# Attention and routing of a gated block: small VectorE work placed on GpSimd, ScalarE and TensorE

## What was changed

- GpSimd takes the layernorm product of each batch's input, the product of source and mask, the third bf16 part, the sums of slots and of tiles' tables, the row scale of the second layernorm, and the expert weights. The weights come from one comparison of slots with the eight kept ones on VectorE, a product and a tree of sums on GpSimd.
- ScalarE takes the first and second bf16 part, the hidden rows (as a scale and a bias), and the copy of the transposed maxima.
- TensorE adds the biases of the projections by a matmul of one row with the mask's row. The maxima are split into their parts ahead of the transpose, on 32 columns, and transposed as bf16.
- The choice of groups uses the eight-largest and replace instructions in place of comparisons of all pairs.
- The order changes too. TensorE does the tokens' transposes, the first two score units and the projections of the next batches ahead of the first transposed scores. The slots of batch b - 2 are taken, scattered and kept in period b, a period later than before. The fills of GpSimd start behind the inputs of the third batch, and the fill of the results stands ahead of the last scatters. The hidden rows have two buffers.

Lines of the diff that carry it; buffers, semaphore names and the packing of the biases on the host are left out:

```diff
-                sp.wait_ge(S["split_ready"], b)
-                sp.nop(nofuse=True)
-                sp.wait_ge(S["v_proj"], b)
+                sp.wait_ge(S["xn_ready"], b)
...
+            def inputs(b):
+                pool.wait_ge(S["src_in"], 16 * (b + 1))
+                pool.wait_ge(S["mask_in"], 16 * (b + 1))
+                if b:
+                    pool.wait_ge(S["v_proj"], b)
+                scale(xn[:, :], xall[:, b, :], mv1[:, b, 0:1], rsq[:, b:b + 1], ALU.subtract, ALU.mult)
+                mul(srcm[:, :], src[:, :], mrow[:, :], ALU.mult)
+                nc.gpsimd.tensor_copy(mk[:, :], mrow[0:1, :]).then_inc(S["xn_ready"], 1)
+            def last_part(b):
+                pool.wait_ge(S["p1_ready"], b + 1)
+                add(parts[:, :, 2, :], qkr[:, :, :], parts[:, :, 1, :], ALU.subtract).then_inc(S["split_ready"], 1)
+            def row_scale(b):
+                pool.wait_ge(S["mv2_ready"], b + 1)
+                chain.step(scale(ve2[:, :], mv2[:, 1:2], EPS, None, ALU.add))
+                chain.step(add(rs2[:, :], ve2[:, :], powc[:, 0:1], ALU.pow))
+                scale(nm2[:, :], mv2[:, 0:1], rs2[:, :], -1.0, ALU.mult, ALU.mult).then_inc(S["rs2_ready"], 1)
+            def slot_sums(b):
+                pool.wait_ge(S["counted"], b + 1)
+                if b:
+                    pool.wait_ge(S["match_ready"], b)
+                chain.step(scale(nbase[:, :], cums[:, :], -1.0, float(P), ALU.add, ALU.mult))
+                chain.step(add(nbase[:, :], nbase[:, :], lim[:, :], ALU.subtract))
+                chain.step(add(dif[:, :], nbase[:, :], base[:, :], ALU.subtract))
+                chain.step(mul(over[:, :], over[:, :], dif[:, :], ALU.mult))
+                chain.step(add(rank[:, :], rank[:, :], base[:, :], ALU.add))
+                chain.step(add(rank[:, :], rank[:, :], over[:, :], ALU.add))
+                mul(slot[:, :], rank[:, :], Mb[:, :], ALU.mult).then_inc(S["slot_ready"], 1)
+                mul(wsel[:, :], sc[:, :], Mb[:, :], ALU.mult)
+            def keep_tiles(b):
+                chain.step(mul(dif[:, :], dif[:, :], new[:, :], ALU.mult))
+                chain.step(add(base[:, :], base[:, :], dif[:, :], ALU.add))
+                chain.step(scale(newp[:, :], new[:, :], float(P), None, ALU.mult))
+                add(lim[:, :], lim[:, :], newp[:, :], ALU.add).then_inc(S["tables_kept"], 1)
+            def weights(b):
+                pool.wait_ge(S["match_ready"], b + 1)
+                chain.step(mul(match[:, :, :], match[:, :, :], wsel[:, :].unsqueeze(1).broadcast_to([P, TOP, E]), ALU.mult))
+                for n in (32, 16, 8, 4, 2):
+                    chain.step(add(match[:, :, 0:n], match[:, :, 0:n], match[:, :, n:2 * n], ALU.add))
+                chain.step(add(w8[:, :], match[:, :, 0], match[:, :, 1], ALU.add))
+                chain.step(add(wtmp[:, 0:4], w8[:, 0:4], w8[:, 4:8], ALU.add))
+                chain.step(add(wtmp[:, 0:2], wtmp[:, 0:2], wtmp[:, 2:4], ALU.add))
+                chain.step(add(wsum[:, :], wtmp[:, 0:1], wtmp[:, 1:2], ALU.add))
+                chain.step(scale(wsum[:, :], wsum[:, :], 1e-20, None, ALU.add))
+                chain.step(add(wsum[:, :], wsum[:, :], minus[:, :], ALU.pow))
+                scale(wall[:, b, :], w8[:, :], wsum[:, :], SCALE, ALU.mult, ALU.mult).then_inc(S["weights_ready"], 1)
+            def take_index(b):
+                pool.wait_ge(S["idx_ready"], b + 1)
+                pool.wait_ge(S["filled"], min(b + 1, B - 1) * FILL_SIGNAL + FILL_FIRST)
+                chain.step(add(slotp[:, :], slots8[:, :], zeros[:, 0:TOP], ALU.add))
+                if b:
+                    pool.wait_ge(S["scattered"], 16 * TOP * b)
+                chain.step(nc.gpsimd.tensor_copy(idx[:, :], slotp[:, :]))
+            def scatter(b, first, last):
+                for k in range(first, last):
+                    pool.indirect_dma_start(tok_rows, bass.IndirectOffsetOnAxis(idx[:, k:k + 1], 0), h[:, b % 2, :],
+                                            None).then_inc(S["scattered"], 16)
+            inputs(0)
+            last_part(0)
+            inputs(1)
+            last_part(1)
+            inputs(2)
+            pool.wait_ge(S["stacked"], STACK)
             fill_rows(0, E + NBUF)
-            def tail(b):
...
-                pool.sem_clear(S["idx_copied"])
+            fill_rows(E + NBUF, FILL_ROWS)
             for b in range(B):
-                fill_rows(b * FILL_ROWS + E + NBUF, FILL_ROWS)
-                tail(b)
+                if b >= 2:
+                    take_index(b - 2)
+                    scatter(b - 2, 0, 3)
+                if b:
+                    row_scale(b - 1)
+                if b >= 2:
+                    scatter(b - 2, 3, TOP)
+                    keep_tiles(b - 2)
+                if b + 2 < B:
+                    last_part(b + 2)
+                if b + 3 < B:
+                    inputs(b + 3)
+                if b >= 2:
+                    weights(b - 2)
+                if b:
+                    fill_rows(b * FILL_ROWS + E + NBUF, FILL_ROWS)
                 fill_results(b)
+                if b:
+                    slot_sums(b - 1)
+            take_index(B - 2)
+            scatter(B - 2, 0, 3)
+            row_scale(B - 1)
+            scatter(B - 2, 3, TOP)
+            keep_tiles(B - 2)
+            weights(B - 2)
+            slot_sums(B - 1)
+            take_index(B - 1)
+            scatter(B - 1, 0, TOP)
+            weights(B - 1)
...
-                    mcol = ws[:, bass.ds(W_MC + 2 * b + s, 1)]
                     ins = nc.scalar.activation(values_of(b % AHEAD, s), vps[:, s, :].rearrange("p (q a d) -> p q a d", q=HH, a=2),
-                                               ACT.Copy, scale=mcol)
+                                               ACT.Copy)
                 ins.then_inc(S["v_ready"], 1)
+            def first_part(b):
+                act.wait_ge(S["qk_proj"], b + 1)
+                if b:
+                    act.wait_ge(S["parts_out"], 16 * b)
+                nc.scalar.activation(parts[:, :, 0, :], qkp, ACT.Copy).then_inc(S["p0_ready"], 1)
+            def second_part(b):
+                act.wait_ge(S["r1_ready"], b + 1)
+                nc.scalar.activation(parts[:, :, 1, :], qkr[:, :, :], ACT.Copy).then_inc(S["p1_ready"], 1)
+            def hidden(b):
+                act.wait_ge(S["rs2_ready"], b + 1)
+                if b >= 2:
+                    act.wait_ge(S["scattered"], 16 * TOP * (b - 1))
+                nc.scalar.activation(h[:, b % 2, :], x1all[:, b, :], ACT.Identity, bias=nm2[:, :], scale=rs2[:, :])\
+                    .then_inc(S["h_ready"], 1)
+            def max_rows(b):
+                act.wait_ge(S["mtp_ready"], b + 1)
+                if b:
+                    act.wait_ge(S["max_stacked"], 16 * PARTS * b)
+                nc.scalar.activation(mt[:, :], mtp, ACT.Copy).then_inc(S["mt_ready"], 1)
             def hidden_t(b):
                 act.wait_ge(S["ht_ready"], b + 1)
...
             def period(b):
+                if b + 2 < B:
+                    stage_values(b + 2)
+                    first_part(b + 2)
                 for n in range(UNITS_S):
                     probs(b, n)
-                    if n == 4 and b + 2 < B:
-                        stage_values(b + 2)
+                    if n == 5 and b:
+                        hidden(b - 1)
+                    if n == 6 and b + 2 < B:
+                        second_part(b + 2)
+                    if n == 7 and b:
+                        hidden_t(b - 1)
                     if n == 9 and b:
-                        hidden_t(b - 1)
-                    if n == 10 and b:
                         router_exp(b - 1)
+                if b + 1 < B:
+                    max_rows(b + 1)
                 act.wait_ge(S["av_quad"], QUADS * (b + 1))
                 nc.scalar.activation(avs[:, :, :], pav[:, :].rearrange("p (a t) -> p a t", a=2), ACT.Copy).then_inc(S["av_copied"], 1)
-            stage_values(0)
-            stage_values(1)
+            for b in range(2):
+                stage_values(b)
+                first_part(b)
+                second_part(b)
+            max_rows(0)
             for b in range(B):
                 period(b)
+            hidden(B - 1)
...
-            def inputs(b):
...
-                split_rest(b)
+            def first_rest(b):
+                dve.wait_ge(S["p0_ready"], b + 1)
+                if b:
+                    dve.wait_ge(S["split_ready"], b)
+                v.tensor_tensor(qkr[:, :, :], qkp, parts[:, :, 0, :], ALU.subtract).then_inc(S["r1_ready"], 1)
             def residual(b):
                 dve.wait_ge(S["ot_ready"], b + 1)
-                step(v.scalar_tensor_tensor(x1[:, :], tps, tg[:, 0:1],
-                                            xall[:, bass.ds(b, 1), :].rearrange("p a t -> p (a t)"), ALU.mult, ALU.add))
-                step(v.bn_stats(st2[:, :], x1[:, :]))
```

(186 more changed lines are left out.)

129 lines of the change are left out of this document (30 added, 99 removed).

## The program it belongs to

```python
# attention, after the layernorm of x: target is x, source is ctx_2048
q = jnp.einsum('oc,bct->bot', Wq, target) + bq[None, :, None]
k = jnp.einsum('oc,bcs->bos', Wk, source) + bk[None, :, None]
v = jnp.einsum('oc,bcs->bos', Wv, source) + bv[None, :, None]
q = q.reshape(b, HEADS, HEAD_DIM, t)
k = k.reshape(b, HEADS, HEAD_DIM, s)
v = v.reshape(b, HEADS, HEAD_DIM, s)
dot = jnp.einsum('bhdt,bhds->bhts', q, k) / math.sqrt(HEAD_DIM)
mask = target_mask[:, :, :, None] * source_mask[:, :, None, :]
dot = mask * dot - (1.0 - mask) * NEG
amap = jax.nn.softmax(dot, axis=-1) * mask
out = jnp.einsum('bhts,bhds->bhdt', amap, v)
return out.reshape(b, HEADS * HEAD_DIM, t)
...
# expert half, on the layernorm of the new x
logits = xf @ gate_w.T
scores = jax.nn.sigmoid(logits)
scores_for_choice = scores + e_bias[None, :]
gs = scores_for_choice.reshape(T, N_GROUP, E // N_GROUP)
group_scores = jax.lax.top_k(gs, 2)[0].sum(-1)
group_idx = jax.lax.top_k(group_scores, TOPK_GROUP)[1]
group_mask = jax.nn.one_hot(group_idx, N_GROUP, dtype=jnp.float32).sum(1)
score_mask = jnp.repeat(group_mask, E // N_GROUP, axis=1)
tmp_scores = jnp.where(score_mask > 0, scores_for_choice, 0.0)
topk_idx = jax.lax.top_k(tmp_scores, TOP_K)[1]
topk_w = jnp.take_along_axis(scores, topk_idx, axis=1)
topk_w = topk_w / (topk_w.sum(-1, keepdims=True) + 1e-20)
topk_w = topk_w * SCALE
rows = jnp.arange(T)
cw = jnp.zeros((T, E), jnp.float32).at[rows[:, None], topk_idx].add(topk_w)

def step(y, we):
    Wg, Wu, Wd, w = we
    g = xf @ Wg.T
    u = xf @ Wu.T
    inter = jax.nn.silu(g) * u
    out = inter @ Wd.T
    return (y + out * w[:, None], None)
y0 = jnp.zeros_like(xf)
y, _ = jax.lax.scan(step, y0, (gate_proj, up_proj, down_proj, cw.T))
y = y.reshape(bsz, seq_len, h)
sg = hidden_states @ shared_gate_w.T
su = hidden_states @ shared_up_w.T
shared_out = jax.nn.silu(sg) * su @ shared_down_w.T
return y + shared_out
...
x = x + jnp.tanh(g_xattn[0]) * _L0_xattn_ref(_layernorm(x, axis=-1), ctx_2048, mask_Bx1x2048_fk1, mask_Bx1x2048_fk1, L0_xattn_Wq, L0_xattn_bq, L0_xattn_Wk, L0_xattn_bk, L0_xattn_Wv, L0_xattn_bv)
x = x + jnp.tanh(g_ffn[0]) * _L0_ffn_ref(_layernorm(x, axis=-1), L0_ffn_gate_w, L0_ffn_e_bias, L0_ffn_gate_proj, L0_ffn_up_proj, L0_ffn_down_proj, L0_ffn_shared_gate_w, L0_ffn_shared_up_w, L0_ffn_shared_down_w)
```

## The kernel as it stood

| what | value |
| --- | --- |
| time, median of 3 runs | 796.63 us (796.57 to 800.45) |
| the profiled execution: its own time, and its span in the trace | 797.89 us, 796.0 us |
| busy over the whole span: TensorE, VectorE | 516.2 us (65%), 412.1 us (52%) |
| busy over the whole span: GpSimd, ScalarE | 178.5 us (22%), 159.3 us (20%) |
| granted TensorE clock, mean of the span | 0.799 |
| 225 to 275 us, of 50: TensorE, VectorE, ScalarE, GpSimd busy | 34.58, 36.37, 14.87, 16.51 us |
| the same stretch: granted clock, DMA share | 0.63, 0.61 |
| 470 to 796 us, of 326: TensorE, VectorE busy | 248.80, 137.46 us |

### Its profile

How to read it: one execution, slowest core, us unless ns; L and a number is a source line. 1 busy time by engine, 2 the same in 40 slices (tenths; PEclk the granted TensorE clock), 3 DMA queues, 4 the chain that set the end, 5 groups by cost and what they waited for, 6 DMA issues and landing times.

```text
span 796.0 us, 9721 instructions
## 1 busy us (share of the span) xinstructions
PE 516.2 (65%) x2410; PEld 303.6 (38%) x2410; DVE 412.1 (52%) x1240; ACT 159.3 (20%) x364; POOL 178.5 (22%) x264
## 2 busy tenths in 40 slices
PE   0225193859574848476528959889888988888600
PEld 0111042425241414142213536556555655655300
DVE  7516152685868686858364513333333333333398
ACT  0000032323231323232311212222222222222100
POOL 0022000023141414050541500000034326042240
PEclk9999985655565666555557989999999999999955
DMA  3069613145455555450514549989999999999820
GB/s 95 28 146 389 189 37 61 36 89 216 80 215 91 202 104 205 85 211 2 212 53 158 185 171 284 281 278 278 291 324 324 304 307 336 321 302 307 302 79 26
DMA packets 70236, 151.28 MB, mean 190 GB/s; under 512 B 9777, under 2 KB 44594, under 8 KB 68922
## 3 DMA queue, kind: packets, MB, share of 16 engines
q1 hardware_dynamic: 53554, 99.06, 43.0%
q0 software_dynamic: 15504, 50.87, 16.8%
q10 hardware_dynamic: 1152, 1.05, 0.4%
HBM read 92.52 MB, written 58.23 MB: 189 GB/s over the span
## 4 chain that ended last, share of the span: by engine, by line
PE 35%; DVE 19%; DMA 18%; issue 14%; POOL 5%; SPq 4%; ACT 4%; DVEq 0%; POOLq 0%
PE ps L1060 11%; DMA XR<-tok_rows 11%; PE pt L1075 6%; DVE acc L859 4%; DVE mx L604 3%; PE pav L930 3%; POOL tok_rows L402 3%; ACT XT L478 3%; PE pt L916 3%; DMA YG<-mt 3%; PE pj L1053 2%; PE ps L896 2%; DMA parts_d<-parts 2%; PE pj L877 2%; DMA ffn_rows<-zeros 1%
## 5 line engine op out<-in xcount | busy, mean ns | idle before, releaser
L1060 PE MATMUL ps<-W,XT 128*128 128x352 f32 x356 | 129.8, 487 | 20.3 <-ACT XT L478 19.9
L604 DVE TENSOR_REDUCE mx<-ps 128x2 f32<-128x512 f32 x128 | 85.5, 687 | 84.8 <-PE ps L896 81.9
L453 ACT ACTIVATE PT<-pt 128x512 f32<-128x512 f32 x128 | 74.8, 597 | 244.7 <-PE pt L916 243.8
L916 PE MATMUL pt<-YG 79*128 79x256 bf16 x256 | 69.5, 374 | 65.3 <-DMA YG<-mt 63.0
L824 DVE TENSOR_TENSOR INT<-SIL,ps 128x176 f32<-128x176 f32 x89 | 30.1, 338 | 155.9 <-ACT SIL L483 155.9
L896 PE MATMUL ps<-YG 76*128 76x256 bf16 x256 | 69.4, 370 | 35.3 <-DVE mx L604 35.2
L1075 PE MATMUL pt<-W,INTT 88*128 88x256 f32 x352 | 90.5, 378 | 0.0
L1060 PEld LDWEIGHTS ps<-W,XT 128*128 128x128 f32 x356 | 60.8, 190 | 60.7 <-ACT XT L478 38.9
L1075 PEld LDWEIGHTS pt<-W,INTT 88*128 88x128 f32 x352 | 66.7, 189 | 23.5
L402 POOL DMA_INDIRECT tok_rows<-h,idx x64 | 62.8, 981 | 19.4 <-issue 16.8
L421 POOL DMA_INDIRECT YG<-ffn_rows,idxall x64 | 61.6, 962 | 19.3 <-issue 17.1
(11 more groups left out here) (162 smaller groups left out, 577.8 us busy)
## 6 DMA issues: line engine op xcount, KB each, us to landing
W<-wexp_dram SPq DMA_DIRECT2D x92, 608.0 KB, 5.2
tok_rows<-zeros POOLq DMA_DIRECT2D x33, 512.0 KB, 7.5
ffn_rows<-zeros POOLq DMA_DIRECT2D x32, 512.0 KB, 4.8
XR<-tok_rows SPq DMA_DIRECT2D x92, 128.0 KB, 5.0
ffn_rows<-YR SPq DMA_DIRECT2D x88, 128.0 KB, 4.8
YG<-parts_d SPq DMA_DIRECT2D x72, 64.0 KB
YG<-parts_d SPq DMA_DIRECT2D x24, 192.0 KB
parts_d<-parts SPq DMA_DIRECT2D x8, 384.0 KB, 2.6
```

The lines of the kernel that those rows point to most:

```text
L453: nc.scalar.activation(PT[:, hp % QUAD, s, :, :], pt[:, n % 2, :].rearrange("p (h t) -> p h t", h=2), ACT.Exp).then_inc(S["probs_ready"], 1)
L604: v.tensor_reduce(mx[:, tt, 2 * u:2 * u + 2], ps[:, n % 2, :].rearrange("p (h s) -> p h s", h=2), AX.X, ALU.max).then_inc(S["s_used"], 1)
L916: last = mm(pt[:, n % 2, a * T:(a + 1) * T], Kst[:, b % AHEAD, head, s * P:(s + 1) * P], Qst[:, b % AHEAD, head, :], start=True, stop=True)
L1060: last = mm(ps[:, n % 2, 0:2 * I], XT[:, n % 2, k, :], W[:, n % NBUF, k * 2 * I:(k + 1) * 2 * I], start=(k == 0), stop=(k == KF - 1))
```

## Timing with the edit

Slower: a run takes 3.7% more time than it did.

| what | before | changed |
| --- | --- | --- |
| time, median | 798.54 us (4 runs, 796.57 to 802.57) | 829.16 us (4 runs, 828.76 to 832.92) |
| ratio to before, 95% interval | | 1.037 (1.032 to 1.042) |
| profiled span | 796.0 us | 826.6 us |
| VectorE busy | 412.1 us | 333.5 us |
| GpSimd busy | 178.5 us | 280.8 us |

The account below looks back on a forecast made before the run. The prediction took VectorE alternating with TensorE as the bound. Savings of 60 us in six full periods, 7 in the first and last, 3 at the start and 14 at the end, 84 cut to 82, gave 715 us, range 693 to 740.

Parts of the forecast that it names:

- The step that failed was the period: Six full periods: work leaving VectorE's path saves some 10 us in each, 60 us in all.
- 27 us of work per batch: GpSimd: some 27 us of work per batch, an estimate, making it the likely next bound near 31 us.
- VectorE's relief: VectorE in each batch: 12 us of its some 31 us removed, not all of it on the path.
- hide in a DMA wait: TensorE's order: projections and two score units ahead of the row maxima's DMA wait save 4 to 5 us per period.
- The way to the other side: GpSimd twice as slow, third part behind scatters delaying the stacking, periods past 41 us: about 810 us; slower had chance 0.04.
- Start: Start of the kernel: GpSimd's fills behind the third input shorten the parts' store of 14.17 us; 3 us net after contention.
- the 7 us for the first and last period: First and last period: 7 us saved, beside the 60 us of the six full periods.
- End: End of the kernel: results' fill of 10.92 us off the path, last hidden rows not waiting for a scatter; 14 us less.

## Afterwards

### Why the prediction was wrong

The prediction said 715 us, faster. The change made the kernel 3.7% slower, 829.16 us against 798.54 us.

**Main cause of the slowdown: the third part of queries and keys was put behind the scatters in GpSimd's order, and so closed a loop of 50.5 us through all engines, where the kernel before took about 41 us per period.** The third part releases the stack (the rows that the scores are computed from) and the next source; they land some 21 us later; GpSimd's and TensorE's work up to the slots takes 15 us more; then 14 us of scatters, row scale and table updates; then comes the next third part, 6.1 us after the second part that it needs. With only GpSimd's order altered, row scale and third part ahead of the scatters and not one instruction less, the loop took 43.9 us and the kernel 806.59 us, 22.6 us less. With the source loaded ahead of the stack as well it took 38.5 us and the kernel 794.32 us: 34.8 us less than the changed kernel, more than all of its loss, and 0.8% faster than the kernel before (interval 0.5 to 1.2%). Row scale and third part were moved together, so the 22.6 us are the price of both places.

**The step that failed was the period.** The prediction took 10 us off each of six periods, as the sum of what leaves VectorE, and checked GpSimd only by its amount: 27 us of work per batch fit in a period of 31 us. That amount was about right, 25.3 us busy in each of two steady periods of 50 us. But an engine with 25 us of work can still set a period of 50 us when its work stands in a row with a transfer that its own output starts. From the second to the last period the changed kernel took 277.6 us, against 242.1 us before.

**Most of the forecast gain was not there with the order put right either.** The two orders account for 34.8 of the 114 us between forecast and outcome; the other 79 us are the gap from 794.32 to 715 us. With both orders put right the stretch from the second to the last period took 233.7 us, 8.4 us less than before the change, where the prediction had 60 us. What the sum of the prediction put at nothing is the time until the stack lands: in the kernel before, the score matmuls waited for VectorE alone (35.2 us in all), in the changed kernel 77.5 us for the stack, and with both orders put right still 51.9 us. One steady period of 38.5 us there was 20.2 us from the third part to the landed stack, 8.2 us of scores and projections behind it, and 10.2 us to the next third part; taking work off VectorE shortens only a part of the last term. This is read from the trace; no run shortened the stack or took the projections from behind it. The start is a second part of the gap: the second period began at 149.9 us there, against 133.0 us before.

**VectorE's relief was near the forecast, and the changed kernel gained nothing by it.** The forecast was 12 us of some 31 per batch. Measured were 78.6 us over 8 batches, 9.8 us each, and 20.6 us busy per steady period instead of 30.6. Its wait ahead of the maxima grew from 84.8 us to 164.3 us.

**That the projections would hide in a DMA wait was wrong.** They and two score units were to save 4 to 5 us per period, standing ahead of the wait for the row maxima. That wait did go, from 63.0 to 5.7 us in all, but the wait for the stack took its place. The two score units stand first and need the stack, and the projections need the source, which comes behind the stack. TensorE waited 9.52 us for the stack and 1.89 us for the input product, and did the projections after that, while VectorE stood idle for 8.44 us, against 5.59 us in a period before. The two bias matmuls that the change added to queries and keys take 1.15 us each, 2.3 us of every period's projections.

**The way to the other side was named, with the wrong price and reason.** The prediction gave it 810 us: slow elementwise work on GpSimd, and a third part behind scatters that delays the stack. The place of the third part was it. Slow work was not the main part: the change of order alone, with the same slow work, gave 22.6 us back; without the 6 us of weights per batch the period fell by 3.7 us and the kernel took 816.37 us, still 2.6% slower than before. GpSimd is slower at this work, though: 1.153 us for the third part where VectorE took 0.692 us, 0.318 us for a table sum where it took 0.225 us. The Trainium skill, page "GPSIMD Engine Reference", section "Engine selection", advises VectorE for elementwise work and calls GpSimd about 2 times slower with two inputs; the trace has 1.4 to 1.7 times. The same section puts one input at roughly line rate; here the input product with two scalars per partition took 1.228 us on GpSimd and 0.424 us on VectorE, 2.9 times, and the measurement decides.

**A wait of 154.9 us was not the loss.** So long GpSimd waited for source transfers, its largest wait in the periods. With a second buffer for the source, loaded ahead of the stack, that wait fell to 43 us and the kernel took 823.12 us, 6 us less, because the stack landed at the same moment and held TensorE. Once the third part stood ahead of the scatters, the same second buffer was worth 12.3 us (from 806.59 to 794.32 us).

**Start: 3 us less forecast, and a share of the 7 us for the first and last period; 15.1 us more measured up to the second period.** The first third part began at 42.56 us, against 34.87 us before, since GpSimd's inputs, the added bias matmuls and the value projections with their copies now stand in a row ahead of the first part. The 19 zero fills of the token rows did leave the store of batch 1 alone, but met that of batch 2, which took 12.4 us instead of 2.8 us, and TensorE waited 20.2 us for that stack. With the fills issued some 40 us later the second period began 8.7 us earlier, and the store of batch 3 took 15.1 us: no gain, 832.74 us. The prediction had allowed for part of this coming back; nearly all of it did, 12.4 us for the store that met the fills, where it was 14.17 us before.

**End: 14 us less forecast, 20.0 us less measured.** From the last period to the first gathered rows 91.2 us became 71.2 us. The fill of the results left the path, as forecast. But the last hidden rows, which were to wait no longer, kept TensorE waiting 9.56 us, behind three scatters, against 9.31 us before: that term gave nothing. Some 9.7 us of the 20 came instead from the attention of the last period, 21.1 us from its first matmul to its last value products where it was 30.7 us, so that the nearness of the sum is in part luck.

What stays open: no run separates the price of the added bias matmuls from that of the hops to ScalarE, none moved the third part without the row scale, and none tried a TensorE order with the projections behind the transposed scores. So the part of the 79 us that each of them holds is not known.

### What to carry to other kernels

When work moves to an idle engine, look at where it lands in that engine's order, and follow each output until the path comes back to the same instruction: the length of that loop is a floor for the period, however low the busy shares are. An output that starts a long transfer goes ahead of everything that nobody waits for soon; here that order alone, with the row scale moved too, was worth 22.6 us. Then ask what the transfer itself adds to the loop, since work taken off another engine does not shorten it. A large wait tells where an engine stands in a loop, not what its removal gives; ask what else lands at the same time.

### What the runs showed of the hardware that was not expected

A 384 KB store that took 2.8 us at the median took 12.4 us behind 19 fills of 512 KB issued on another queue. With these fills issued 40 us later and four more right behind them, that store was quick and the next one took 15.1 us. Source loads of 128 KB, issued right behind the stack's loads, landed after 12.2 us at the median.
